# Earlier register loads for the expert tiles, and shorter distances in the routing chains of chunks 2 and 3

## The chip, the cores and the metric

The kernel runs on one core of one Trainium2 chip. The time is that of the device for one launch, in microseconds (us). Before the change it is 507.41 us, the median of three runs (506.35 to 508.54).

The engines are named as the profile names them: PE (TensorE; PEld is its weight load), DVE (VectorE), ACT (ScalarE), POOL (GpSimd) and SP (SyncE, which here only issues DMAs). Each engine works through its own list of instructions in order, and they wait for one another on semaphores.

## The reference, cut to what matters

```python
xn = layernorm(x)                                   # (2, 1024, 128), 2048 tokens
out = x + recurrence_block(xn) + attention_moe_block(xn)

# attention_moe_block
h = rmsnorm(x, g1);  c = h @ w_down                 # 16 heads of 4 elements
q, k, v = rope(c @ wq), rope(c @ wk), c @ wv
o = softmax(causal(q k^T / 2)) v
x = x + o @ w_up;  res = x
t = rmsnorm(x, g2)
probs = softmax(t @ router_w)                       # 8 experts
vals, idx = top_k(probs, 2);  w = vals / sum(vals)
y = sum over the 2 chosen experts e of w_e * ((silu(t @ w1[e]) * (t @ w3[e])) @ w2[e])
return res + y

# recurrence_block: h_t = a_t * h_(t-1) + z_t * g(x_t), both gates from xn @ W + b,
# then layernorm(xn + h) * gamma + beta
```

## The kernel before, in words

The 2048 tokens stand in four chunks of 512 (0 to 3; chunks 0 and 1 are one sequence, 2 and 3 the other). **Attention** is done in 16 units, one for a chunk and a group of four heads: units 12 to 15 belong to chunk 3. For each unit PE first fills score tiles (lines 1110, 1113 and 1115) whose row maxima DVE takes (`negm`, line 825). POOL splits the maxima (event `m`, lines 563 to 569), PE transposes the queries with them (`q2T`, line 1125) and then goes through the steps: a score product (line 1139), the exponential on ACT (line 685), for the four blocks on the diagonal a mask on POOL (line 578), and the product with the values (`pv`, line 1157). The fills of one unit stand between the steps of the unit before, so that DVE and ACT both have work. The last unit, 15, has no fills beside it.

After the last unit of a chunk comes its **routing chain** (function `post`): `oTT`, `up`, `rms2`, `tT`, `router`, then 19 small `gate` steps that find the two experts and their weights. They run on PE, ACT, DVE and POOL in turn. Tokens are routed in two parts: part 0 is chunks 0 to 2, part 1 is chunk 3. When the last chunk of a part has its gates, 16 `posd` steps on DVE compute each token's place in a table sorted by expert (the 13th, line 967, writes the indices; the last, line 977, the register values of the experts). Then POOL writes the rows to their places with indirect DMAs, `slots<-t_rows,idx` (event `disp`, line 616): 24 for part 0 and 8 for part 1. SP loads the table back (`xsload`, line 467); DVE waits for that load at the same event before it makes `yidx` (line 984).

The **expert loop** has 46 tiles of 128 rows: 31 of part 0, then 15 of part 1. For a tile PE transposes the rows (`mT`, line 1216), multiplies them with the two first matrices of the tile's expert (`mU`, the up product, line 1227), transposes the result of the gating (`mH`, line 1237) and multiplies with the third matrix (`mD`, line 1247). Between them stand ACT (lines 702, 710, 717) and DVE (`hid`, line 991, and `hidT`, line 997), and POOL writes the tile's rows out with an indirect DMA (`y_rows`, line 624). Which expert a tile has is known only at run time: PE reads the column offset into a register with a `value_load` right ahead of the up product. On PE a round of the loop is `mT` of tile i+1, `mU` of i, `mH` of i-1, `mD` of i-2. The recurrence (four times, once for a chunk; lines 1257 and 1264 on PE) stands between the tiles.

The **order** of all this is not worked out on the chip. The function `plan` gives every event a planned time from a table of numbers, sorts the events, and every engine takes its own instructions in that order. A planned time only sets the order: what an engine does is to wait for its semaphores at each instruction. The numbers of the routing chain are `POST_LAGS` (one row for each of chunks 0 to 2: distances of up, rms2, tT, router and the first gate from `oTT`, then the distance between gates), `LAST_POST_AT` and `LAST_LAGS` (the same for chunk 3) and `DISPATCH` (for each part: from the last gate to the first `posd`, between `posd` steps, from the first `posd` to the first write, between writes).

Of the kernel before, what the change touches and what calls it, by code (L numbers as in the profile page):

```python
# [25 lines left out]
EXPERTS, FF = 8, 256  # L26
# [4 lines left out]
EW = 3 * FF  # L31
# [4 lines left out]
SLOT_TILES = [(p, i) for p, count in enumerate(STILES) for i in range(count)]  # L36
# [3 lines left out]
POS_STEPS = 16  # L40
# [14 lines left out]
def steps_of(n):  # L55

    out = []
    for kt in range(TILES * (n % 2 + 1)):
# [16 lines left out]
POST_AT = [23.0, 10.59, 8.0]  # L75

POST_LAGS = [[2.3, 4.6, 7.37, 9.55, 11.61, 1.6], [2.3, 4.6, 7.37, 9.55, 11.61, 1.6],
             [2.3, 4.6, 7.37, 9.55, 11.61, 0.6]]
DISPATCH = [[1.0, 0.6, 8.0, 1.25], [0.6, 0.55, 8.0, 1.2]]

RECURRENCE = [0.0, 1.8, 3.2, 3.8, 4.5, 7.0, 10.0, 11.5, 15.0]
RECURRENCE_EVENTS = [("ak",), ("ah",), ("sigmoid", 1), ("sigmoid", 2), ("scan",), ("hT",), ("ystat",), ("yn",),
                     ("acc",)]
RECURRENCE_AT = [2.5, 17.0, 31.0, 45.0]
LAST_POST_AT = 6.03
LAST_LAGS = [1.28, 2.56, 6.4, 7.4, 9.21, 0.65]
TILE_US = 1.78
MOE_AT = 1.2
EARLY_U = [7.0, 3.5, 1.0]
# [13 lines left out]
def plan():  # L103
# [3 lines left out]
    def add(time, *event):  # L107
        items.append((time, len(items), event))
# [64 lines left out]
    for p, chunks in enumerate(PARTS):  # L173
        done = at + MOE_AT + TILE_US * sum(STILES[:p + 1]) + SLOT_LAGS[-1]
        for k, n in enumerate(chunks):
            add(done + 3.0 * k, "yload", n)
            add(done + 6.0 + 5.0 * k, "fin", n)
    post(add, NCH - 1, at + LAST_POST_AT, LAST_LAGS)
    items.sort(key=lambda i: (i[0], i[1]))
# [7 lines left out]
def post(add, n, at, lags):  # L187
# [6 lines left out]
    for p in part:  # L194
        first, each, disp, every = DISPATCH[p]
        last = at + gate + step * GATE_STEPS + first
# [25 lines left out]
def build(nc, x, W, b, gamma, beta, g1, g2, w_downT, wqkv, w_up, router_w, w_experts, rope, lower, counts, out):  # L222
# [6 lines left out]
    with ExitStack() as ctx:  # L229
# [76 lines left out]
        eoff = [sb(f"eoff{p}", [128, STILES[p]], i32) for p in range(2)]  # L306
# [44 lines left out]
        moe_loaded = sem("moe_loaded")  # L351
# [33 lines left out]
        pos_steps = sem("pos_steps")  # L385
# [665 lines left out]
        def _(pe):  # L1051
# [14 lines left out]
                    pe.wait_ge(misc_free, MISC[key])  # L1066

            expert = {}
            for event, *at in SCHEDULE:
                if event == "xT":  # L1070
                    n, = at
# [126 lines left out]
                elif event == "pos":  # L1198

                    p, = at  # L1200
# [7 lines left out]
                elif event == "mT":  # L1208
                    i, = at
                    p, li = SLOT_TILES[i]  # L1210
# [6 lines left out]
                elif event == "mU":  # L1217
                    i, = at
                    p, li = SLOT_TILES[i]
                    if li == 0:  # L1220
                        pe.wait_ge(moe_loaded, 16)
                        pe.wait_ge(pos_steps, POS_STEPS * (p + 1))
                    expert[i] = pe.value_load(eoff[p][0:1, li:li + 1], min_val=0, max_val=EW * (EXPERTS - 1))
                    pe.wait_ge(xt_ready, i + 1)
                    if i >= 3:
                        pe.wait_ge(hid_done, i - 2)
                    pe.matmul(hb[i % 3], xT[:, i % 3, :], w_all[:, bass.ds(expert[i], 2 * FF)], start=True, stop=True)\  # L1227
                        .then_inc(h_full, 1)
                elif event == "mH":
                    i, = at  # L1230
                    pe.wait_ge(hid_done, i + 1)
# [7 lines left out]
                elif event == "mD":  # L1239
                    i, = at  # L1240
# [82 lines left out]
```

## Time and profile before

| | |
|---|---|
| median of 3 runs | 507.41 us |
| the profiled execution | 509.05 us |
| its span in the trace | 507.3 us |
| mean granted TensorE clock | 0.947 of full speed |
| attention ends (last `pv` of unit 15) | 361.4 us |
| first tile of the expert loop on PE | 348.7 us |
| last write of the loop's results | 497.5 us |

Times of rows are from the start of the span. A row of the timeline has a start, the time it took, the engine, the line, and in brackets how long the engine had been idle and what ended that. The profiled execution lasts 1.75 us longer than its span, and 1.64 us longer than the median of the runs. An average share of a whole run says little here: attention is held by DVE, ACT and PE in turn, the expert loop by PE, and two stretches by POOL.

### The profile page before, as it was taken

How to read it: one execution, taken by the hardware profiler on the slowest of the kernel's cores; microseconds unless marked ns; L12 is line 12 of the kernel's file. 1: busy time of each engine (PE TensorE's matmuls, PEld its weight loads, DVE VectorE, ACT ScalarE, POOL GpSimd, SP SyncE). 2: the span in 40 equal slices, each digit the busy share in tenths (PEclk: the TensorE clock that was granted, in tenths of full speed). 3: DMA queues.
4: the chain of work that ended last, by engine and by line, in shares of the span. 5: the costliest groups of instructions: out<-in, count | busy, mean ns of one | idle time of the engine just before them, and what ended most of it. 6: DMA issues, size and time to landing. Idle time of an engine off the chain costs nothing.

```text
span 507.3 us, 7932 instructions
## 1 busy us (share of the span) xinstructions
PE 398.7 (79%) x2611; PEld 198.6 (39%) x2644; DVE 321.4 (63%) x641; ACT 259.8 (51%) x516; POOL 214.6 (42%) x312
## 2 busy tenths in 40 slices
PE   3474979899888988897798998977689779449890
PEld 1243444334434342554343433212256446235450
DVE  1848549887877957576998799600264776146451
ACT  2121835566466656764455666656535654414440
POOL 6514262222631314354123306781166367816652
PEclk9978989999999999999999999989987998959996
DMA  3052193000001000010000000116000001130432
GB/s 103 0 193 119 42 186 58 1 1 0 2 0 43 2 0 1 12 32 2 1 2 1 0 1 23 53 42 175 1 16 16 21 20 47 33 88 13 127 103 62
DMA packets 27030, 20.82 MB, mean 41 GB/s; under 512 B 3209, under 2 KB 25805, under 8 KB 26864
## 3 DMA queue, kind: packets, MB, share of 16 engines
q1 hardware_dynamic: 23248, 15.83, 12.0%
q0 software_dynamic: 2496, 4.24, 2.6%
q8 instruction: 23, 0.38, 0.3%
q10 hardware_dynamic: 1248, 0.26, 0.3%
q14 instruction: 15, 0.12, 0.1%
HBM read 9.87 MB, written 9.25 MB: 38 GB/s over the span
## 4 chain that ended last, share of the span: by engine, by line
PE 43%; DVE 20%; POOL 12%; ACT 11%; issue 8%; DMA 4%; SPq 0%; ACTq 0%; POOLq 0%; another core or an unknown queue 0%; DVEq 0%
PE pv L1157 10%; DVE negm L825 9%; PE s L1139 7%; ACT P L685 5%; PE s L1227 5%; POOL slots L616 4%; PE s L1113 4%; ACT qkT L665 2%; PE s L1110 2%; POOL y_rows L624 2%; PE pv L1247 2%; PE misc L1081 2%; PE s L1237 2%; PE s L1115 2%; POOL P L578 1%
## 5 line engine op out<-in xcount | busy, mean ns | idle before, releaser
L685 ACT ACTIVATE P<-s 128x512 f32<-128x512 f32 (+1 forms) x304 | 165.9, 574 | 106.0 <-PE s L1139 99.6
L825 DVE TENSOR_REDUCE negm<-s 128x1 f32<-128x640 f32 (+6 forms) x176 | 176.9, 1024 | 52.1 <-PE s L1115 50.5
L1139 PE MATMUL s<-q2T,kpad_words 128*128 128x512 bf16 (+3 forms) x367 | 102.3, 329 | 8.1 <-ACT P L685 5.2
L578 POOL TENSOR_SCALAR_AFFINE_SELECT P<-P 128x512 f32<-128x512 f32 x64 | 41.0, 642 | 120.4 <-ACT P L685 120.2
L1157 PE MATMUL pv<-P,vaug 128*32 128x512 f32 (+3 forms) x768 | 83.5, 507 | 8.4 <-POOL P L578 8.2
L1113 PE MATMUL s<-kpad_words,qkT 128*128 128x128 bf16 (+3 forms) x254 | 70.2, 310 | 6.6 <-DVE negm L825 5.0
L624 POOL DMA_INDIRECT y_rows<-ysb,yidx x46 | 48.6, 1056 | 52.5 <-ACT ysb L717 43.7
L1139 PEld LDWEIGHTS s<-q2T,kpad_words 128*128 128x128 bf16 x384 | 33.0, 99 | 74.5 <-ACT P L685 57.0
L1227 PE MATMUL s<-w_all,xT 128*128 x92 | 54.6, 678 | 5.1 <-DVE hid L991 2.3
L1115 PE MATMUL s<-msk,idh 128*128 128x128 bf16 x256 | 54.5, 226 | 1.0 <-DVE negm L825 0.9
L1110 PE MATMUL s<-kpad_words,qkT 128*128 128x512 bf16 x114 | 43.6, 382 | 11.0 <-DVE negm L825 9.9
L1237 PE MATMUL s<-idf,hid 128*128 128x128 f32 x92 | 19.4, 294 | 23.7 <-DVE hid L991 23.7
L616 POOL DMA_INDIRECT slots<-t_rows,idx x32 | 31.1, 972 | 10.0 <-issue 8.0
L1113 PEld LDWEIGHTS s<-kpad_words,qkT 128*128 128x128 bf16 x256 | 26.0, 102 | 23.3 <-issue 8.6
L997 DVE COPY hidT<-s 128x256 f32<-128x256 f32 x46 | 19.4, 421 | 24.4 <-PE s L1237 23.9
L717 ACT ACTIVATE ysb<-pv,xs 128x128 f32<-128x128 f32 x46 | 16.8, 365 | 32.1 <-PE pv L1247 31.5
L1115 PEld LDWEIGHTS s<-msk,idh 128*128 128x128 bf16 x256 | 26.0, 102 | 18.0 <-issue 0.9
L1237 PEld LDWEIGHTS s<-idf,hid 128*128 128x128 f32 x92 | 12.6, 150 | 51.8 <-DVE hid L991 37.6
L1247 PE MATMUL pv<-w_all,hidT 128*128 x184 | 30.7, 293 | 1.9 <-ACT ysb L717 1.9
L710 ACT ACTIVATE sl<-s 128x256 f32<-128x256 f32 x46 | 17.6, 382 | 26.1 <-PE s L1227 26.1
L1247 PEld LDWEIGHTS pv<-w_all,hidT 128*128 128x128 f32 x184 | 26.4, 205 | 4.0 <-issue 4.0
L1157 PEld LDWEIGHTS pv<-P,vaug 128*32 128x32 f32 x768 | 15.5, 108 | 27.7 <-issue 17.8
(190 smaller groups left out, 491.7 us busy)
## 6 DMA issues: line engine op xcount, KB each, us to landing
w_all<-in_w_experts SPq DMA_DIRECT2D x1, 3072.0 KB, 10.5
kpad_words<-qkT SPq DMA_DIRECT2D x16, 128.0 KB, 2.4
yg<-y_rows SPq DMA_DIRECT2D x8, 256.0 KB, 3.2
slots<-zrow SPq DMA_DIRECT2D x1, 2015.0 KB, 12.1
xs<-slots SPq DMA_DIRECT2D x3, 585.0 KB, 6.8
xin<-in_x SPq DMA_DIRECT2D x4, 256.0 KB, 4.6
out<-yg SPq DMA_DIRECT2D x4, 256.0 KB, 2.2
slots<-zrow SPq DMA_DIRECT2D x1, 975.0 KB, 16.6
```

What stands on the lines that cost most here:

```text
L578: pool.affine_select(out=tri, in_=tri, compare_op=ALU.is_ge, fill=0.0, base=0, pattern=[[0, GH], [1, 128]], channel_multiplier=-1).then_in ...
L616: pool.indirect_dma_start(slots[p], bass.IndirectOffsetOnAxis(ap=idx[p][:, c, tile:tile + 1], axis=0), t_rows[:, tile, c, :], None).then_i ...
L624: pool.indirect_dma_start(y_rows, bass.IndirectOffsetOnAxis(ap=yidx[p][:, li:li + 1], axis=0), ysb[:, i % YBUFS, :], None, bounds_check=2 ...
L685: act.activation(P[:, quad % 2, heads[0]:heads[-1] + 1, 0:w], s2[s % 2][:, 0:w * len(heads)].rearrange("p (j q) -> p j q", q=w), ACT.Exp, ...
L825: dve.tensor_reduce(negm[:, u % 2, t, heads[0]:heads[-1] + 1], src, axis=AX.X, op=ALU.max, negate=True).then_inc(s1_free, 1)
L1110: pe.matmul(s1[f % 2][:, base:base + CHUNK], q, kpad[KPART[n - 1]][:, GH * g + j, :], start=True, stop=True)
L1113: pe.matmul(s1[f % 2][:, base:base + own], q, kpad[KPART[n]][:, GH * g + j, 0:own], start=True, stop=False)
L1115: last = pe.matmul(s1[f % 2][:, base + own - 128:base + own], idh[:, :], msk[:, :], start=False, stop=True)
L1139: last = pe.matmul(s2[s % 2][:, w * i:w * (i + 1)], part[:, GH * g + j, 128 * (kt % TILES):128 * (kt % TILES + 1)], q2T[:, u % 2, CHUNK - ...
L1157: last = pe.matmul(pv[32 * j:32 * (j + 1), CHUNK - w:CHUNK], vaug[:, TILES * (n - n % 2) + kt, col:col + 32], P[:, quad % 2, j, 0:w], star ...
L1227: pe.matmul(hb[i % 3], xT[:, i % 3, :], w_all[:, bass.ds(expert[i], 2 * FF)], start=True, stop=True)\
L1247: last = pe.matmul(yp, hidT[:, i % 3, f, :], w_all[:, bass.ds(expert[i] + (2 * FF + 128 * f), 128)], start=(f == 0), stop=(f == 1))
```

## The change

On PE the `value_load` of tile i+1 (function `fetch`, with the two waits that the first tile of a part has) stands behind the up product of tile i, where the load of tile i stood ahead of its own product. The tables of the plan get smaller numbers for chunk 2, for chunk 3 and for both parts' `posd` steps and writes. Nothing that is computed changes.

```diff
 POST_LAGS = [[2.3, 4.6, 7.37, 9.55, 11.61, 1.6], [2.3, 4.6, 7.37, 9.55, 11.61, 1.6],
-             [2.3, 4.6, 7.37, 9.55, 11.61, 0.6]]
-DISPATCH = [[1.0, 0.6, 8.0, 1.25], [0.6, 0.55, 8.0, 1.2]]
+             [1.4, 2.8, 5.2, 7.2, 9.0, 0.45]]
+DISPATCH = [[0.8, 0.4, 5.6, 1.25], [0.6, 0.4, 5.6, 1.27]]
...
-LAST_POST_AT = 6.03
-LAST_LAGS = [1.28, 2.56, 6.4, 7.4, 9.21, 0.65]
+LAST_POST_AT = 4.5
+LAST_LAGS = [1.28, 2.56, 5.4, 6.6, 8.0, 0.4]
...
+            def fetch(i):
+
+                p, li = SLOT_TILES[i]
+                if li == 0:
+                    pe.wait_ge(moe_loaded, 16)
+                    pe.wait_ge(pos_steps, POS_STEPS * (p + 1))
+                expert[i] = pe.value_load(eoff[p][0:1, li:li + 1], min_val=0, max_val=EW * (EXPERTS - 1))
...
                 elif event == "mU":
                     i, = at
                     p, li = SLOT_TILES[i]
-                    if li == 0:
-                        pe.wait_ge(moe_loaded, 16)
-                        pe.wait_ge(pos_steps, POS_STEPS * (p + 1))
-                    expert[i] = pe.value_load(eoff[p][0:1, li:li + 1], min_val=0, max_val=EW * (EXPERTS - 1))
+                    if i == 0:
+                        fetch(0)
                     pe.wait_ge(xt_ready, i + 1)
                     if i >= 3:
                         pe.wait_ge(hid_done, i - 2)
                     pe.matmul(hb[i % 3], xT[:, i % 3, :], w_all[:, bass.ds(expert[i], 2 * FF)], start=True, stop=True)\
                         .then_inc(h_full, 1)
+                    if i + 1 < len(SLOT_TILES):
+                        fetch(i + 1)
```

The first place is POOL's list where the writes of part 0 begin, beside the masks of units 13 and 14. `slots<-t_rows,idx` is one of the 24 writes, `AFFINE_SELECT P<-P` a mask, and `CAST qst<-negm` the first of the four instructions that split the maxima. Before, up to the split for unit 15:

```order
L578 AFFINE_SELECT P<-P 128x4x128
L616 DMA slots<-t_rows,idx 3968x130
L578 AFFINE_SELECT P<-P 128x4x128
L616 DMA slots<-t_rows,idx 3968x130
L578 AFFINE_SELECT P<-P 128x4x128
L616 DMA slots<-t_rows,idx 3968x130 x13
L578 AFFINE_SELECT P<-P 128x4x128
L616 DMA slots<-t_rows,idx 3968x130
L563 CAST qst<-negm 128x4x4
```

After the change, from the first write on (the split here is that for unit 14; behind these rows come a mask, a write and the split for unit 15):

```order
L616 DMA slots<-t_rows,idx 3968x130 x4
L578 AFFINE_SELECT P<-P 128x4x128
L616 DMA slots<-t_rows,idx 3968x130
L563 CAST qst<-negm 128x4x4
L565 TENSOR_TENSOR mr<-negm,qst 128x16
L567 CAST qst<-mr 128x4x4
L569 TENSOR_TENSOR qst<-mr,qst 128x4x4
L616 DMA slots<-t_rows,idx 3968x130
L578 AFFINE_SELECT P<-P 128x4x128
L616 DMA slots<-t_rows,idx 3968x130 x2
L578 AFFINE_SELECT P<-P 128x4x128 x2
L616 DMA slots<-t_rows,idx 3968x130 x13
```

Between the first write and the split for unit 15 stand 16 writes and three masks before, and 22 writes, five masks and the split for unit 14 after. Five of the 24 writes stood behind the last mask of unit 14; none does after the change.

The second place is DVE's list, where the `posd` steps of part 0 stand between the maxima (`negm`) of units 14 and 15. `cnt<-A` (line 947) is the fifth of these steps and `CAST idx<-posw` the thirteenth. Before, from the fifth step on:

```order
L947 TENSOR_REDUCE cnt<-A 128x8
L949 SCALAR_TENSOR_TENSOR cnt<-ones_f,cnt 128x8
L951 TENSOR_TENSOR cnt<-cnt 128x8
L825 TENSOR_REDUCE negm<-s_1 128x1
L953 SCALAR_TENSOR_TENSOR cnt<-cnt,A 128x8
L956 TENSOR_TENSOR A<-A,cnt 128x96
L960 TENSOR_TENSOR mk<-mk,A 128x192
L825 TENSOR_REDUCE negm<-s_0 128x1
L963 TENSOR_REDUCE posw<-mk 128x24
L825 TENSOR_REDUCE negm<-s_1 128x1
L965 TENSOR_SCALAR posw<-posw 128x24
L967 CAST idx<-posw 128x24
```

After the change, from the fifth step to the thirteenth maximum of unit 14:

```order
L947 TENSOR_REDUCE cnt<-A 128x8
L949 SCALAR_TENSOR_TENSOR cnt<-ones_f,cnt 128x8
L825 TENSOR_REDUCE negm<-s_0 128x1
L951 TENSOR_TENSOR cnt<-cnt 128x8
L953 SCALAR_TENSOR_TENSOR cnt<-cnt,A 128x8
L956 TENSOR_TENSOR A<-A,cnt 128x96
L825 TENSOR_REDUCE negm<-s_1 128x1
L960 TENSOR_TENSOR mk<-mk,A 128x192
L963 TENSOR_REDUCE posw<-mk 128x24
L965 TENSOR_SCALAR posw<-posw 128x24
L967 CAST idx<-posw 128x24
L825 TENSOR_REDUCE negm<-s_0 128x1
```

Before, the thirteenth step comes after 18 maxima of units 14 and 15, after the change ahead of unit 14's thirteenth; the steps stand closer together. In the list for part 1 the same steps stand between the tiles of the expert loop: the index step comes behind `hid` of tile 18 before and of tile 12 after, and the wait for the loaded table (line 984) comes behind `hid` of tile 24 before and of tile 18 after. POOL's eight writes of part 1 begin behind the 17th `y_rows` before, behind the 11th after.

## Rows read from the trace of the kernel before

**Rows 1.** The page: the span, and busy time of each engine.

```profile
span 507.3 us, 7932 instructions
...
PE 398.7 (79%) x2611; PEld 198.6 (39%) x2644; DVE 321.4 (63%) x641; ACT 259.8 (51%) x516; POOL 214.6 (42%) x312
```

**Rows 2.** Timeline of POOL, 303 to 333 us: start, us, engine, line, what.

```profile
303.42 0.64 POOL L578 TENSOR_SCALAR_AFFINE_SELECT P<-P 128x512 f32<-128x512 f32 x1 [16.18 <-ACT P L685]
...
309.25 1.23 POOL L616 DMA_INDIRECT slots<-t_rows,idx  x1 [1.50 <-DVE idx L967]
...
311.32 0.98 POOL L616 DMA_INDIRECT slots<-t_rows,idx  x1 [0.18 <-issue]
...
313.13 0.97 POOL L616 DMA_INDIRECT slots<-t_rows,idx  x1 [0.17 <-issue]
314.41 0.96 POOL L616 DMA_INDIRECT slots<-t_rows,idx  x1 [0.30 <-issue]
...
329.28 0.64 POOL L578 TENSOR_SCALAR_AFFINE_SELECT P<-P 128x512 f32<-128x512 f32 x1
...
331.08 0.27 POOL L563 CAST qst<-negm 128x16 bf16<-128x16 f32 x1
...
332.43 1.01 POOL L616 DMA_INDIRECT slots<-t_rows,idx  x1
```

**Rows 3.** Busy us (instructions) of each engine in a stretch, granted clock, DMA.

```profile
288.00:327.60 39.60, 35.93 (x243) 13.58 (x246) 36.25 (x65) 26.05 (x47) 17.23 (x22) 1.00 0.07 23
```

**Rows 4.** Timeline of DVE, 298 to 309 us.

```profile
298.67 1.22 DVE L825 TENSOR_REDUCE negm<-s 128x1 f32<-128x1024 f32 x1
299.81 0.34 DVE L937 TENSOR_TENSOR_SCAN A<-ones_f,misc 128x96 f32<-128x96 f32 x1
...
308.15 0.18 DVE L967 CAST idx<-posw 128x24 uint32<-128x24 f32 x1
```

**Rows 5.** Timeline of PE, the products with the values, 311 to 335 us.

```profile
311.29 0.64 PE L1157 MATMUL pv<-P,vaug 128*32 128x256 f32 x8
...
330.07 1.06 PE L1157 MATMUL pv<-P,vaug 128*32 128x512 f32 x8 [1.04 <-POOL P L578]
...
334.25 1.44 PE L1157 MATMUL pv<-P,vaug 128*32 128x384 f32 x8 [1.48 <-POOL P L578]
```

**Rows 6.** Timeline of DVE: index step and table wait of part 1.

```profile
419.33 0.16 DVE L967 CAST idx<-posw 128x8 uint32<-128x8 f32 x1
...
449.26 0.17 DVE L984 TENSOR_SCALAR yidx<-xs 128x15 uint32<-128x15 f32 x1 [14.46 <-DMA xs<-slots]
```

**Rows 7.** Timeline of POOL: the first of part 1's writes.

```profile
421.55 0.96 POOL L616 DMA_INDIRECT slots<-t_rows,idx  x1 [0.30 <-issue]
```

**Rows 8.** Chain that ended last, 440 to 449 us: start, us, what.

```profile
440.99 2.28 DMA slots<-t_rows,idx
...
444.30 4.84 DMA xs<-slots
```

**Rows 9.** Timeline of PE in the expert loop, 462 to 476 us.

```profile
462.94 1.02 PE L1227 MATMUL s<-w_all,xT 128*128 x2
...
468.40 0.27 PE L1216 MATMUL s<-idf,xs 128*128 128x128 f32 x1
468.51 1.02 PE L1227 MATMUL s<-w_all,xT 128*128 x2
...
470.04 0.27 PE L1216 MATMUL s<-idf,xs 128*128 128x128 f32 x1
...
475.86 1.12 PE L1227 MATMUL s<-w_all,xT 128*128 x2
```

**Rows 10.** Timeline of PE: a gate product of the recurrence ahead of an up product.

```profile
389.87 1.02 PE L1257 MATMUL s<-xnT,W_sb 128*128 128x512 f32 x2
```

**Rows 11.** Timeline of the weight loads: up products of two tiles.

```profile
390.30 0.19 PEld L1227 LDWEIGHTS s<-w_all,xT 128*128 128x128 f32 x1 [0.24 <-issue]
...
397.10 0.30 PEld L1227 LDWEIGHTS s<-w_all,xT 128*128 128x128 f32 x2 [0.57 <-issue]
```

## The prediction

> **What bounds the kernel now.** I read the chain that ended last first, then the timelines of the engines it passes through, then the weight loads. The span is 507.3 us with PE busy for 79% of it [rows 1], but three stretches have limits of their own.
>
> Up to about 309 us DVE has hardly a gap: 36.25 us busy of 39.60 from 288 to 327.6 us, most of it row maxima [rows 3]. The 13 placement steps of part 0 that lead to the indices stand between them and end at 308.33 us [rows 4].
>
> From 309.25 us the chain runs through POOL. One write follows another after 1.265 us (0.96 busy, 0.30 issue), also where a mask of the attention is ready behind it, and a mask between two writes adds 0.55 us (311.32 to 313.13 less 1.265) [rows 2]. PE waits 1.04 us for a mask at 330.07 and 1.48 us for the next at 334.25, and the split for unit 15 begins at 331.08 [rows 2, 5]. Unit 15 can't start earlier, so the end of attention hangs on how far POOL has come with its writes.
>
> In the expert loop PE is the limit: between 462.94 and 475.86 us it goes through seven tiles, 1.846 us each, and where it is packed a tile takes 1.64 us (468.40 to 470.04) [rows 9]. The loop has one hole. The last write of part 1 is issued at 440.99 us and lands 2.28 us later, SP's loads end at 449.14, and DVE has stood at the table for 14.46 us, since 434.80 [rows 6, 8].
>
> **The change part by part. The writes of part 0.** DVE now has the 13 steps ahead of the thirteenth maximum of unit 14, which began at 298.67 us [rows 4]. The 13 steps took 299.81 to 308.33, 8.5 us with five maxima among them; without those (about 4.8 us, three of 1.14 net and two of 0.7) they are 3.7 us. DVE has no gap to put them in, so I put the end at 298.67 + 3.7 = 302.4 us, and the first write 0.92 us behind it as before: 303.3, that is 5.95 us earlier. But the split for unit 15 now has 22 writes ahead of it in place of 16: 6 x 1.265 = 7.6 us more. Two more masks are 1.1 us, and the split for unit 14, now behind the first write, takes 1.35 less 0.30 = 1.05 us [rows 2]. That is 9.75 us more work from a start 5.95 us earlier: the split for unit 15 begins 3.8 us later, at 334.9. The masks of unit 14 move with it, but for the last, ahead of which one write less stands. There is a second way to the same delay: the third mask of unit 13 comes behind eight writes, two masks and a split (12.0 us) and ends at 303.3 + 12.0 + 0.6 = 315.9, where PE took its product at 311.29 [rows 5]. It meets the first in unit 14. Nothing covers either, since PE takes steps in order and unit 15 has no fills beside it. What the earlier writes free at the end (the 24th ends some 4 us sooner) helps nobody: PE transposed the first tile without waiting for the table.
> I take +3.8 us. The bound below is 0: it takes the steps done at 298.7, all 3.7 us put into gaps that DVE has ahead of this stretch, where it waits for PE. The bound above is +6, with the steps 2 us later, since router and gates stand so close now that DVE and ACT wait for the chain's own latency.
>
> A rule that speaks against the change, and it is in no term: the first write took 1.23 us, the others 0.96, and DVE's two-input steps ran beside it [rows 2]. The Trainium skill, GPSIMD Engine Reference, Key points, says that POOL shares its SBUF interfaces with VectorE and contends with instructions that have two SBUF inputs. By it the three steps that follow the indices would stretch one write as before, and the trace agrees; were four writes stretched, the sum would be 0.8 us higher.
>
> **The writes of part 1.** The whole packet moves by six tiles: index step from behind tile 18 to behind tile 12, table wait from behind tile 24 to behind tile 18, first write from behind the 17th `y_rows` to behind the 11th. Where the hole stands costs nothing by itself, since the tiles that it held up then come behind it; only its length counts. DVE needs the same six tiles from index to table wait (419.49 to 434.80, 15.3 us). POOL has the same between first and last write: eight writes, five `y_rows` and one pair of recurrence events, 20.4 us (421.55 to 441.95) [rows 6 to 8]. Behind it come the same 7.2 us of two DMAs (441.95 to 449.14). One thing differs: before, the first write began 2.06 us after the index step, behind a `y_rows`; now the 11th `y_rows` should be out by then, and 0.9 us is left. So the hole shrinks by 1.2 us. Bounds: down by 7.3, to the DMAs' 7.2 alone, if POOL keeps up; up by 3, if POOL waits for the recurrence's norm inside the packet or the tiles ahead of the hole run faster than its writes.
>
> **The register loads.** An up product begins 0.11 us behind the start of its transpose when PE has work queued (468.40, 468.51), but its weight load comes 0.57 us after the load before it at 397.10, for "issue", and not for data [rows 9, 11]. That is the register read, seen when PE had caught up with its queue. Now it lies behind an up product that takes 1.02 to 1.12 us [rows 9]. A case of this kind is in the trace: the recurrence's product of the same length runs from 389.87, and the up product's weights, behind a register read, load at 390.30, in its second pass, on time [rows 10, 11]. So I count the read as hidden, and a tile falls towards 1.64 us. Ahead of the hole that buys little, as the hole's end is set by POOL. Behind it are 27 tiles: 27 x (1.846 - 1.64) = 5.6 us if all were like the seven. Some wait for the table's output, for the lower granted clock right behind the hole or for the recurrence, so I take three quarters, -4.2 us. Bounds: 0, if PE then waits for `hid` at the next instruction in place of it, and -6.
> The Trainium skill (Advanced Engine Details and Errata, Sequencer Loop) says that a control instruction runs in the sequencer while other engine instructions can be read and queued. By it alone the reads would cost nothing in either place, and the term would be 0; the 0.57 us gap shows that it is not so where the queue is empty.
>
> **Chunk 3's chain.** `up`, `tT` and the router product come one or two tiles earlier. PE still has to wait for POOL's `t_rows` behind `rms2`, now at an earlier tile; the chain's length is that of its instructions. 0, with 1 us either way.
>
> **The sum** against the profiled execution: 509.05 + 3.8 - 1.2 - 4.2 = 507.4, that is 1.6 us less. I take 1.9 less, for the 0.3 us that tiles ahead of the hole save before POOL limits them. The median is 1.64 us below that execution, and from its 507.41 the forecast is 505.5 us. What a measurement of this kernel can't tell from no change is about 0.5%, or 2.5 us.
>
> **The rivals.** *A, the writes shut in the masks and nothing pays.* Slower. The mechanism is the one of part 0, with the steps at 304.4 (+5.8), and the hole and the loop as they are (-1 together): 507.4 + 4.8 = 512.2. It decides once the first write comes later than 302: from there each us of it is a us at the end. For it speaks that DVE is 92% busy where 13 steps are squeezed in; against it that gaps ahead of the up products, like the 0.57 us at 397.10, are plain in the loop.
>
> *B, the registers were hidden anyway.* PE is held by the round trip over ACT and DVE, and mH waits where mU waited. Then 507.4 + 3.8 - 1.2 = 510.0. For it: several gaps of PE in the loop end with `hid`. Against it: in the seven tiles from 462.94 PE ran without a gap of that kind, and an up product and its `mH` lie a whole tile and another up product apart, over 2 us, for one pass over ACT and one over DVE.
>
> *C, the hole for chunk 3 closes.* If POOL is less crowded at the earlier tiles, its packet takes some 15 us and not 20.4, and the hole falls to 9 us: 507.4 + 3.8 - 5.4 - 4.2 = 501.6. For it: before tile 17 POOL had idle time at almost every tile. Against it: the packet itself has 17 instructions of 1 to 1.3 us, and the tiles' output comes in at its own pace beside them.
>
> *D, attention isn't delayed* (the steps fit DVE's gaps, bound 0): 505.5 - 3.8 = 501.7. It goes with C in the count.
>
> **How the numbers follow.** The forecast has 0.45 (its own range 502.5 to 508), A 0.17, B 0.15, C and D 0.23. Faster by over 0.5% (below 504.9): all of C and D and a little over a third of the forecast's, 0.40. Slower (above 509.9): A, half of B, 0.24. Within: 0.36. The range goes from 499.5 to 511.5; it takes in C, D, B and the near part of A, and leaves out the far ends of both sides.
>
> **What would show it.** Right: the first write of part 0 at 302 to 304 us; the split for unit 15 at 334 to 336 and the last product of unit 15 at 364 to 366 (361.4 before); DVE's wait at part 1's table at 12 to 15 us, some 11 us earlier in the trace; no `issue` gap ahead of the up product's weight load, and tiles of 1.65 to 1.75 us behind the hole. Wrong: attention ending at 361 to 362 (D), a wait for `hid` of 0.2 us or more at each `mH` (B), or a gap of "issue" that has moved from the up product to the product with `hid`, which would mean that the read isn't hidden behind a running product.

## The result and the profile after

The changed kernel takes 521.15 us (median of 4 runs, 519.78 to 521.60) and the kernel before 506.97 (4 runs, 506.35 to 508.54): a ratio of 1.0244, 95% interval 1.0198 to 1.0289, so 12.4 us slower. The quotient of these two medians is 1.0280, or 14.2 us; the ratio is given as it was recorded, and why it is lower isn't on record. Further down, the ratios leave out the slower executions that the kernel before has at times, and the medians don't. The forecast was 505.5 us, its range 499.5 to 511.5; sign, size and range are wrong. The profiled execution took 521.44 us. Its page:

```profile
span 519.7 us, 7932 instructions
...
PE 395.4 (76%) x2611; PEld 198.4 (38%) x2644; DVE 320.8 (62%) x641; ACT 259.5 (50%) x516; POOL 216.4 (42%) x312
```

The busy times are those of before within 4 us [rows 1]; the loss is idle time. Part 0's writes on POOL (start, us, what), which answer to [rows 2]:

```profile
304.11 1.23 POOL L616 DMA_INDIRECT slots<-t_rows,idx  x1 [15.48 <-DVE idx L967]
...
335.70 0.27 POOL L563 CAST qst<-negm 128x16 bf16<-128x16 f32 x1
```

The first write begins 5.1 us earlier, and the split for unit 15 4.6 us later: 31.6 us lie between them, where 21.8 did. But attention ends another 7.5 us later than that: the copy of unit 15's result comes at 373.59, where it came at 361.50. Timeline of DVE and PE behind it:

```profile
351.19 0.18 DVE L984 TENSOR_SCALAR yidx<-xs 128x31 uint32<-128x31 f32 x1 [17.75 <-DMA xs<-slots]
351.29 0.68 DVE L830 COPY pvs<-pv 128x512 f32<-128x512 f32 x1
...
352.12 1.94 PE L1166 MATMUL pv<-P,vaug 128*32 128x512 f32 x8 [6.66 <-DVE pvs L830]
...
373.59 0.69 DVE L830 COPY pvs<-pv 128x512 f32<-128x512 f32 x1 [17.58 <-PE pv L1166]
```

DVE stands at part 0's table for 17.75 us, and the copy of unit 14's result, which empties PE's accumulator, comes behind it. PE's first product of unit 15 with the values waits 6.66 us for that copy and then takes 1.94 us where such a product took 1.06 [rows 5], at half the granted clock. Before, the copy ran first, and DVE stood at the table later, when nothing was queued behind it that unit 15 needed:

```profile
339.78 0.69 DVE L830 COPY pvs<-pv 128x512 f32<-128x512 f32 x1 [12.22 <-PE pv L1157]
355.07 0.19 DVE L984 TENSOR_SCALAR yidx<-xs 128x31 uint32<-128x31 f32 x1 [14.60 <-DMA xs<-slots]
```

The chain of waits (start, us) shows what PE hangs on: a write, its landing, the loads, DVE's table, the copy.

```profile
338.91 2.32 DMA slots<-t_rows,idx
...
343.67 7.40 DMA xs<-slots
...
351.19 0.18 DVE yidx L984
351.38 0.61 DVE pvs L830
```

Part 1, answering to [rows 6]: the index step stands six tiles earlier, and the wait is 1.4 us shorter.

```profile
419.75 0.17 DVE L967 CAST idx<-posw 128x8 uint32<-128x8 f32 x1
...
449.67 0.17 DVE L984 TENSOR_SCALAR yidx<-xs 128x15 uint32<-128x15 f32 x1 [13.10 <-DMA xs<-slots]
```

The loop's tiles have the predicted shape where they are packed, 1.64 us apart [rows 9]:

```profile
455.01 0.27 PE L1225 MATMUL s<-idf,xs 128*128 128x128 f32 x1
455.12 1.02 PE L1234 MATMUL s<-w_all,xT 128*128 x2
456.65 0.27 PE L1225 MATMUL s<-idf,xs 128*128 128x128 f32 x1
```

And chunk 3's chain, DVE and PE, first after, then before (`t_rows` are the rows that `tT` on PE transposes, `lg` the logits of the router product):

```profile
382.59 1.09 DVE L1008 TENSOR_TENSOR rec<-rec 128x512 f32<-128x512 f32 x1
...
383.72 2.17 DVE L1013 TENSOR_TENSOR_SCAN rec<-rec 128x512 f32<-128x512 f32 x1
...
391.70 1.12 PE L1197 MATMUL misc<-idf,t_rows 128*128 128x128 f32 x4 [3.08 <-POOL t_rows L603]
...
396.50 0.19 DVE L862 COPY lg<-misc 128x32 f32<-128x32 f32 x1 [7.38 <-PE misc L1204]
```

```profile
369.82 0.69 DVE L1008 TENSOR_TENSOR rec<-rec 128x512 f32<-128x512 f32 x1 [0.92 <-ACT rec L743]
370.54 1.22 DVE L1013 TENSOR_TENSOR_SCAN rec<-rec 128x512 f32<-128x512 f32 x1
...
380.87 0.66 PE L1188 MATMUL misc<-idf,t_rows 128*128 128x128 f32 x4 [1.84 <-POOL t_rows L603]
...
384.21 0.19 DVE L862 COPY lg<-misc 128x32 f32<-128x32 f32 x1 [1.24 <-PE misc L1195]
```

PE asks for `t_rows` 3.08 us too early instead of 1.84, and DVE stands at the logits for 7.38 us instead of 1.24, with the copies and products of the next tiles behind it. This is no accident of one execution: the wait at the logits is 5.61 to 7.52 us in the six traces whose `tT`, router product and gates stand at the changed places (the changed kernel and, below, `a3_wait_behind`, `a4_chain3`, `c1_chain3_old_writes`, `c2_after_both_late` and `c3_chain3_wait_late`), and 0.42 to 1.37 us in the other fourteen.

### The profile page after: what moved, and what is told of

It is laid out like the page before. It is cut to its first block, busy times and chain, and to the rows that moved or that the text cites. A ratio compares the mean times of both kernels' runs of the same rounds, so it can differ in the third digit from the quotient of the medians.

```text
span 519.7 us, 7932 instructions
## 1 busy us (share of the span) xinstructions
PE 395.4 (76%) x2611; PEld 198.4 (38%) x2644; DVE 320.8 (62%) x641; ACT 259.5 (50%) x516; POOL 216.4 (42%) x312
## 4 chain that ended last, share of the span: by engine, by line
PE 37%; DVE 20%; POOL 15%; issue 10%; ACT 9%; DMA 6%; SPq 1%; ACTq 0%; POOLq 0%; DVEq 0%
PE pv L1166 9%; DVE negm L825 9%; PE s L1148 6%; POOL slots L616 5%; ACT P L685 5%; PE s L1122 4%; POOL y_rows L624 3%; PE s L1234 3%; DMA xs<-slots 2%; PE s L1119 2%; ACT qkT L665 2%; PE misc L1090 2%; POOL P L578 2%; PE s L1124 1%; PE pv L1256 1%
## 5 line engine op out<-in xcount | busy, mean ns | idle before, releaser
L1166 PE MATMUL pv<-P,vaug 128*32 128x512 f32 (+3 forms) x768 | 82.7, 502 | 17.6 <-POOL P L578 10.1
L624 POOL DMA_INDIRECT y_rows<-ysb,yidx x46 | 50.0, 1086 | 35.5 <-ACT ysb L717 24.4
L1234 PE MATMUL s<-w_all,xT 128*128 x92 | 50.9, 637 | 1.1 <-ACT xT L702 1.1
L1246 PEld LDWEIGHTS s<-idf,hid 128*128 128x128 f32 x92 | 11.8, 148 | 62.1 <-DVE hid L991 53.3
L710 ACT ACTIVATE sl<-s 128x256 f32<-128x256 f32 x46 | 17.6, 383 | 15.1 <-PE s L1234 15.1
```

The lines of the kernel that those rows point to most:

```text
L624: pool.indirect_dma_start(y_rows, bass.IndirectOffsetOnAxis(ap=yidx[p][:, li:li + 1], axis=0), ysb[:, i % YBUFS, :], None, bounds_check=2 ...
L1166: last = pe.matmul(pv[32 * j:32 * (j + 1), CHUNK - w:CHUNK], vaug[:, TILES * (n - n % 2) + kt, col:col + 32], P[:, quad % 2, j, 0:w], star ...
```

## The experiments

All were timed against the kernel before on the same chip. Its median moved from 507.0 to 510.7 us from one round of runs to the next, and on one chip from 507.02 to 508.53, so I compare ratios, and give the difference as ratio less 1 times 507.

| kernel | median us | ratio [95% interval] | us to before |
|---|---|---|---|
| changed | 521.15 | 1.0244 [1.0198, 1.0289] | +12.4 |
| a1_registers | 507.18 | 1.0015 [0.9976, 1.0053] | +0.8 |
| a2_chain2 | 518.87 | 1.0255 [1.0184, 1.0326] | +12.9 |
| a3_wait_behind | 511.50 | 1.0103 [1.0035, 1.0172] | +5.2 |
| a4_chain3 | 513.67 | 1.0161 [1.0100, 1.0222] | +8.2 |
| b1_wait_ahead | 524.39 | 1.0298 [1.0233, 1.0362] | +15.1 |
| b2_chain2_old_writes | 510.30 | 1.0011 [0.9978, 1.0044] | +0.6 |
| b3_wait_late | 497.59 | 0.9800 [0.9725, 0.9875] | -10.1 |
| b4_registers_wait_late | 498.62 | 0.9815 [0.9754, 0.9876] | -9.4 |
| c1_chain3_old_writes | 514.05 | 1.0118 [1.0032, 1.0204] | +6.0 |
| c2_after_both_late | 504.05 | 0.9895 [0.9803, 0.9988] | -5.3 |
| c3_chain3_wait_late | 503.61 | 0.9902 [0.9858, 0.9945] | -5.0 |
| c4_three_reads | 527.97 | 1.0366 [1.0281, 1.0451] | +18.6 |
| d1_three_reads_behind | 522.99 | 1.0274 [1.0175, 1.0374] | +13.9 |
| d2_norm_later | 496.00 | 0.9733 [0.9649, 0.9816] | -13.5 |
| d3_norm_later_registers | 494.23 | 0.9714 [0.9623, 0.9804] | -14.5 |
| d4_up_early | 497.28 | 0.9743 [0.9653, 0.9833] | -13.0 |
| e1_all_that_paid | 491.87 | 0.9703 [0.9657, 0.9750] | -15.1 |
| e2_one_read | 497.01 | 0.9777 [0.9734, 0.9820] | -11.3 |

**The parts alone.** `a1_registers`: the kernel before with `fetch` and its two calls.

> The kernel before with the register loads alone. Theory T (the read is seen only when PE has caught up, and an up product hides it): 2 to 4 us faster than before, 503 to 505, no issue gap ahead of the up products, tiles of 1.64 us where PE is packed, and a hole at part 1's table that is about 1 us longer than 14.46. Rival B (PE is held by the round trip over DVE anyway): within 1 us of before. Rival S (the slowdown comes from the reads): 10 us or more slower.

`a2_chain2`:

```diff
-             [2.3, 4.6, 7.37, 9.55, 11.61, 0.6]]
-DISPATCH = [[1.0, 0.6, 8.0, 1.25], [0.6, 0.55, 8.0, 1.2]]
+             [1.4, 2.8, 5.2, 7.2, 9.0, 0.45]]
+DISPATCH = [[0.8, 0.4, 5.6, 1.25], [0.6, 0.55, 8.0, 1.2]]
```

> The kernel before with the shorter distances of chunk 2 and part 0 alone. Theory T (POOL's writes ahead of the masks cost 4 to 5 us and DVE's wait for part 0's table, now ahead of the copy of unit 14's result, 7 to 8 more): 11 to 13 us slower than before, about 519, first write near 304, split for unit 15 near 335.7, PE waiting some 6.7 us for the copy, attention ending near 373.5. Rival (the loss is made in the expert loop by chunk 3's distances): less than 5 us slower.

`a4_chain3`: the kernel before with the changed kernel's `LAST_POST_AT`, `LAST_LAGS` and second row of `DISPATCH`.

> The kernel before with the shorter distances of chunk 3 and part 1 alone. Theory T: attention ends as before, at 361.4; DVE and PE wait longer for the router product in the first tiles (7.4 us on DVE in the changed kernel), the hole is 13 to 14 us long, and the time is 1 to 4 us above before, 508 to 511. Rival (the chain pays as it should, since the table comes earlier): 2 us or more below before.

The registers alone change nothing that can be measured, as rival B said; chunk 2 alone costs all of it (12.9 us), and its trace has the wait again: 17.72 us at the table, 5.98 us on PE. Chunk 3 alone costs 8.2 us, where the prediction had nothing and the expectation 1 to 4, although its hole is down to 11.85 us. The parts add to more than the whole, 21.9 for 12.4 us, and their intervals (2 to 3.6 us either way) don't explain all of that.

**The wait at part 0's table.** `a3_wait_behind` is the changed kernel, where the wait has an event and a planned time of its own:

```diff
         add(last + disp + every * 2 * PTILES[p], "xsload", p)
+        add(YIDX_AT[p] or last + disp + every * 2 * PTILES[p], "yidx", p)
...
-                elif event == "xsload":
+                elif event == "yidx":
```

with `YIDX_AT = [240.5, None]`, behind the copy of unit 14's result.

> The changed kernel, with DVE's wait for part 0's table (and the step behind it) moved behind the copy and the two steps of unit 14's output; nothing else moves. Theory T: PE's wait of 6.66 us goes, attention ends 7 to 8 us earlier, near 366, and the time falls by about 7 us, to 513 to 515; what is left against before is the 4 to 5 us of the masks and 2 to 3 in the expert loop. Rival (the late masks carry the whole loss, and DVE's wait lies beside them): 519 or more.

```profile
344.54 0.69 DVE L832 COPY pvs<-pv 128x512 f32<-128x512 f32 x1 [10.87 <-PE pv L1168]
...
351.77 0.19 DVE L986 TENSOR_SCALAR yidx<-xs 128x31 uint32<-128x31 f32 x1 [3.10 <-DMA xs<-slots]
...
366.21 0.69 DVE L832 COPY pvs<-pv 128x512 f32<-128x512 f32 x1 [14.26 <-PE pv L1168]
```

One instruction back in its place: 7.1 us of the 12.4 are gone (the ratios' difference, uncertain by 4 us either way; 9.7 by the medians), and attention ends 7.4 us earlier. `b1_wait_ahead` is the counterpart, the kernel before with `YIDX_AT = [232.15, None]` and nothing else.

> The kernel before, with one instruction's place changed: DVE's wait for part 0's table (with the small operation behind it) stands one place earlier, ahead of the copy of unit 14's result, as in the changed kernel; all distances are as before. Theory 1 (the wait ahead of the copy is the larger part of the loss): the table lands at about 355 us, the copy of unit 14's result, which ended at 339.8, can't come before it, and PE's first product of unit 15 with V moves from 341.5 to about 356. Attention ends some 13 us later, at 374 to 376 us, and the kernel takes 519 to 522 us. Theory 2 (the masks behind the writes are the loss, and the wait is cover that would have been there anyway): within 2 us of 507.

```profile
356.60 0.19 DVE L986 TENSOR_SCALAR yidx<-xs 128x31 uint32<-128x31 f32 x1 [26.47 <-DMA xs<-slots]
356.71 0.68 DVE L832 COPY pvs<-pv 128x512 f32<-128x512 f32 x1
...
357.54 1.94 PE L1159 MATMUL pv<-P,vaug 128*32 128x512 f32 x8 [13.78 <-DVE pvs L832]
```

The copy comes at 356.71 instead of 339.78, PE's wait of 13.78 us is the price, and the kernel pays 15.1. Attention ends at 379.95, some 4 us later than theory 1 had it, and the time is above its range, so the wait costs more than I had worked out, and theory 2 is out: the place alone makes a loss of this size. In the changed kernel it costs less, since the masks would hold the copy until 344.54 (`a3_wait_behind`) and the rows land earlier: 344.54 to 351.29 are 6.8 us.

`b2_chain2_old_writes` is `a2_chain2` with `[0.8, 0.4, 13.66, 1.25]`, so that writes, loads and wait keep their planned times.

> The kernel before, with chunk 2's routing chain at the shorter distances, but the row writes, the loads and DVE's wait for the table at the planned times of before (the distance from the indices to the first write is 13.66 in place of 8.0). Theory 1 (the loss is what the earlier places of writes and wait do): the order of the writes against masks, splits and the copy is that of before; the first write comes at 308 us or a little earlier, attention ends at 360 to 362 us, and the kernel takes 505.5 to 508 us. Theory 2 (DVE, 92% busy, pays for the 13 steps squeezed in between the maxima): attention ends 2 us or more later even so, and the kernel takes 509 us or more.

The indices were ready at 303.59 us and waited for their writes; the shorter lags cost 0.6 us, nothing measurable. In its trace, though, attention ended at 364.50, as theory 2 said, but it ended at 364.57 in `b3_wait_late` too, which is the kernel before up to there, where the profile before has 361.50. In the twelve traces in which the placement steps, writes, masks and waits of this stretch stand as before, with at most one read a tile, it ends at 360.91 to 365.43 us. Single executions lie over 4 us apart there, and a difference of a few us between two traces decides nothing.

**The hole in the loop.** `b3_wait_late` is the kernel before with `YIDX_AT = [None, 315.0]`: DVE's wait comes behind its `hid` of tile 31, the first tile of part 1.

> The kernel before, with DVE's wait for part 1's table six to seven tiles later, behind the product with the up half of tile 31, the first of part 1. Theory 1 (the hole in the expert loop is DVE standing at the table with hid of tiles 25 to 30 queued behind it): PE goes on through tile 30 while the rows land, the hole of 12.6 us on PE shrinks to 2 to 3 us, and the kernel takes 496 to 499 us. Theory 2 (the output writes of the first part on POOL and their DMAs set the end): the hole goes but the time comes back later, 503 us or more.

Table by stretch, `b3_wait_late`, then before (busy us of PE, PEld, DVE, ACT, POOL, granted clock, DMA share, GB/s):

```profile
440.00:460.00 20.00, 17.08 (x85) 10.70 (x86) 13.06 (x38) 9.90 (x29) 16.19 (x17) 1.00 0.27 76
```

```profile
440.00:460.00 20.00, 8.54 (x32) 5.70 (x33) 6.85 (x14) 3.64 (x11) 6.04 (x6) 0.66 0.25 70
```

The hole is gone altogether. The kernel is 10.1 us faster by ratio, 13.1 by the medians. The hole was never the transfer's: tiles 25 to 30 of part 0 were queued on DVE behind a table that only part 1's output asks for. `c2_after_both_late` is the changed kernel with both waits late (`[240.5, 315.0]`).

> The changed kernel, with DVE's wait for part 0's table behind the copy of unit 14's result and the wait for part 1's behind the product with the up half of tile 31. Theory 1 (the hole's price is DVE's wait alone and adds to what the rest of the change costs): a3_wait_behind less the 13 us that b3_wait_late gained, 497 to 500 us. Theory 2 (with the hole gone the writes' place is what pays, since the rows land 10 us before they are asked for): 494 to 497. Theory 3 (the masks' 4.6 us and chunk 3's 5 stay in full on top of b3_wait_late): 503 or more.

It stands 4.8 us above `b3_wait_late`: with both waits out of the way the rest of the change still costs. Its interval is 4.7 us either way, so that the three theories' ranges can't all be told apart. It stands beside `c3_chain3_wait_late` (below: -5.0 us against its -5.3), which has chunk 3's part of the change alone.

**Chunk 3.** `c1_chain3_old_writes` is the kernel before with the new `LAST_POST_AT` and `LAST_LAGS`, and 15.49 for 8.0 in `DISPATCH`, so that part 1's writes keep their place.

> The kernel before, with chunk 3's routing chain at the shorter distances up to the indices (start 4.5 for 6.03, the five lags and the step of the gates), but the row writes, the loads and DVE's wait for the table at the planned times of before. Theory 1 (the loss of a4, 5 to 7 us, comes from the chain: rms2's steps meet the recurrence's scan, tT on PE waits 3.09 us for POOL, DVE stands at the router's logits for 7.5 us and the clock falls): the same waits show near 380 us and the kernel takes 511 to 514 us. Theory 2 (it comes from the writes and the hole, six tiles earlier): no such loss, 506 to 509 us.

`c3_chain3_wait_late` is `a4_chain3` with the table wait of `b3_wait_late`.

> b3_wait_late with chunk 3's distances and part 1's writes as in the changed kernel. Theory 1 (chunk 3's shorter chain costs what it cost in a4, for its own waits near 380 us): b3_wait_late plus 5 us, 501 to 504 us. Theory 2 (the cost was that six more tiles stood behind the hole, which is gone): 496 to 499 us, as b3_wait_late.

Both cost about what the theory of the chain said (6.0 us; 5.1 above `b3_wait_late`, uncertain by 4.4 either way), so neither the writes nor the hole make it. `d4_up_early` moves only the first half of the chain, on `b3_wait_late`:

```diff
-LAST_POST_AT = 6.03
-LAST_LAGS = [1.28, 2.56, 6.4, 7.4, 9.21, 0.65]
+LAST_POST_AT = 4.5
+LAST_LAGS = [1.28, 2.56, 7.93, 8.93, 10.74, 0.65]
```

> b3_wait_late, with only the first half of chunk 3's chain earlier (its start 4.5 for 6.03: oTT, up and rms2 1.53 us earlier in the plan), while tT, the router product, the gates, the indices and the writes keep their planned times. Theory 1 (chunk 3's loss comes from PE's tT and DVE's logits copy asked for one or two tiles too early): as b3_wait_late's 497.6 or up to 1 us below. Theory 2 (it comes from the order of the first half, with rms2 behind scan on DVE): 500 or more.

DVE in `d4_up_early`, then in `c1_chain3_old_writes`:

```profile
375.56 2.17 DVE L1015 TENSOR_TENSOR_SCAN rec<-rec 128x512 f32<-128x512 f32 x1
377.66 0.66 DVE L856 TENSOR_REDUCE rs<-tTf 128x4 f32<-128x512 f32 x1
...
387.36 0.19 DVE L864 COPY lg<-misc 128x32 f32<-128x32 f32 x1 [0.42 <-PE misc L1197]
```

```profile
373.24 2.17 DVE L1013 TENSOR_TENSOR_SCAN rec<-rec 128x512 f32<-128x512 f32 x1
...
375.33 0.65 DVE L854 TENSOR_REDUCE rs<-tTf 128x4 f32<-128x512 f32 x1
...
384.24 0.19 DVE L862 COPY lg<-misc 128x32 f32<-128x32 f32 x1 [5.61 <-PE misc L1195]
```

Both have the slow scan ahead of the norm's reduction; only one stands at the logits for 5.61 us. So that order, which I had suspected, costs nothing that these runs can tell (`d4_up_early` is 2.9 us below `b3_wait_late` by ratio, within their intervals), and the loss lies in the half that `d4_up_early` leaves alone: the transpose on PE, the logits and what follows them, asked for before the chain can deliver. Which instruction of that half holds it was not separated.

**The registers.** `b4_registers_wait_late` is `b3_wait_late` with `fetch`.

> As b3_wait_late, and PE loads the next tile's register behind the current up product. Theory 1 (the registers pay once PE isn't stopped by the hole, some 0.1 us a tile over 46 tiles): 3 us or more below b3_wait_late. Theory 2 (what the register load gives, the wait for hid takes back, and POOL's output writes at one per 1.27 to 1.7 us limit the loop): within 1.5 us of it.

`c4_three_reads` and `d1_three_reads_behind` repeat the read twice more, ahead of the up product (on `b3_wait_late`) and behind it (on `b4_registers_wait_late`).

> b3_wait_late with each tile's expert register read three times in a row at the old place, ahead of the up product, in place of once. A size for the disputed cost. Theory 1 (PE's sequencer runs ahead of the array over the loop, so that a read at the old place is mostly covered): two more reads a tile cost little, below 3 us in all. Theory 2 (each read stands in PE's way in full, the 0.57 us seen in one place): 92 reads by 0.2 to 0.57 us, 15 us or more.

> b4_registers_wait_late with the next tile's register read three times in a row behind the up product, in place of once (c4_three_reads has the same three ahead of the product: 528 us, 0.31 us a read). Theory 1 (a read behind a running product is covered by it, 1.02 to 1.12 us for three reads of some 0.3): within 5 us of b4_registers_wait_late's 498.6. Theory 2 (a read stands in the way of PE's sequencer wherever it is): some 29 us more than that, 525 or more.

Two more reads cost 28.7 us ahead of the product, 0.62 a tile, and 23.3 us behind it, 0.51 a tile. They are means over unlike tiles: the up products of the first three tiles stand among the steps of unit 15, and from the copy of unit 14's result to that of unit 15's `c4_three_reads` takes 28.7 us where `b3_wait_late` takes 22.2, and `d1_three_reads_behind` 26.9 where `b4_registers_wait_late` takes 22.1. So some 6.5 and 4.8 us are lost in attention by three tiles, and about 0.5 and 0.4 us a tile in the other 43. The second misses both of its theories: I had taken a read at 0.3 us. PE in `d1_three_reads_behind`:

```profile
441.54 1.02 PE L1238 MATMUL s<-w_all,xT 128*128 x2
...
443.44 0.20 PEld L1250 LDWEIGHTS s<-idf,hid 128*128 128x128 f32 x2 [1.71 <-issue]
```

From the start of the product to the next weight load 1.90 us pass. If the reads start with the product, one takes 0.63 us, and the product's 1.02 us cover one in full and three not. `c4_three_reads` agrees: three reads ahead of the product leave PE idle for 2.02 us, which is 0.67 each, and one read left 0.57 [rows 11].

```profile
356.86 1.12 PE L1231 MATMUL s<-w_all,xT 128*128 x2 [2.02 <-issue]
```

The waits ahead of weight loads from 395 to 480 us (total, times, longest) show it for one read: first `b3_wait_late`, then `b4_registers_wait_late`, then `e2_one_read`.

```profile
PEld s L1239 <- DVE hid L993: 19.2, 22, 2.9
PEld s L1239 <- issue: 10.1, 36, 0.6
PEld s L1229 <- issue: 9.4, 21, 0.8
```

```profile
PEld s L1248 <- DVE hid L993: 33.7, 32, 4.5
PEld s L1248 <- issue: 3.7, 13, 0.6
...
PEld s L1236 <- issue: 0.8, 3, 0.3
```

```profile
PEld s L1239 <- DVE hid L993: 33.3, 33, 4.5
PEld s L1239 <- issue: 5.6, 19, 0.6
```

The gaps for "issue" fall by 15.0 us, and the waits for `hid` grow by 14.5: what was saved is taken back one for one. `e2_one_read` is `b3_wait_late` with `expert[i] = expert[0] if i else pe.value_load(...)`.

> b3_wait_late with the first tile's register used for all 46 tiles: 45 reads are left out, and the address steps ahead of the products that hang on them; all tiles use the first tile's expert. Theory 1 (the loop is held by hid's way over ACT, DVE and POOL's pace as soon as the reads are gone): 3 us or less below b3_wait_late's 497.6. Theory 2 (reads and address steps stand in PE's way in full, 0.3 us a read by c4_three_reads and some 0.2 for each of two address steps): 15 us or more below, 482 or less.

With one read for the whole loop, and the first tile's expert in all tiles, the kernel is at 0.9777, where `b3_wait_late` is at 0.9800: 1.2 us, uncertain by 4.4 either way. That is the ceiling of every edit of the reads: nothing that these runs can tell from zero. By the waits, PE isn't the loop's limit, as I had written before the change; `hid` is, over ACT and DVE and what stands between them there. One such thing is DVE's wait for POOL's norm, in `b3_wait_late` and in `b4_registers_wait_late`:

```profile
432.32 1.12 DVE L1035 TENSOR_SCALAR rec<-rec,ymv,yrs 128x128 f32<-128x128 f32 x4 [2.80 <-POOL yrs L634]
```

```profile
433.66 1.11 DVE L1035 TENSOR_SCALAR rec<-rec,ymv,yrs 128x128 f32<-128x128 f32 x4 [4.03 <-POOL yrs L634]
```

`d2_norm_later` and `d3_norm_later_registers` put it one tile later, without and with `fetch`:

```diff
-RECURRENCE = [0.0, 1.8, 3.2, 3.8, 4.5, 7.0, 10.0, 11.5, 15.0]
+RECURRENCE = [0.0, 1.8, 3.2, 3.8, 4.5, 7.0, 10.0, 13.3, 16.8]
```

> b3_wait_late, with the recurrence's yn and acc events one tile later for all four chunks (13.3 and 16.8 for 11.5 and 15.0), so that DVE reaches the norm of POOL one tile later. Theory 1 (DVE's wait for POOL's norm, 2.80 us at 432 in b3_wait_late, holds hid and so PE): a gain of 1.5 to 4 us, 493 to 496. Theory 2 (POOL's pace sets the stretch, and the wait shows elsewhere): within 1.5 us of b3_wait_late's 497.6.

> d2_norm_later with the register load behind the up product. Theory 1 (the registers' gain was taken back by DVE's wait for POOL's norm, 4.03 us in b4 for 2.80 in b3): 3 us or more below d2_norm_later, 489 to 493. Theory 2 (POOL's row transfers limit the loop in any order): within 1.5 us of d2_norm_later.

They are 3.4 and 4.4 us better than `b3_wait_late` by ratio, with intervals that overlap its own; between the two lies 1.0 us, not the 3 of theory 1, so nothing shows that this wait ate the registers' gain. `e1_all_that_paid` joins `d3_norm_later_registers` and `d4_up_early`'s two lines.

> The kernel before with all that paid: DVE's wait for part 1's table behind tile 31's product, the recurrence's norm one tile later, the first half of chunk 3's chain 1.53 us earlier, and the register load behind the up product. Theory: d3_norm_later_registers (494.2) less at most 1 us for the first half, 492.5 to 494.5, a ratio of 0.968 to 0.973 to the kernel before.

It takes 491.87 us (6 runs, 490.16 to 495.91), with the ratio in the expected range and the median 0.6 us below it, 3.0% less than the kernel before and 5.3% less than the changed one by the ratios (0.9703 / 1.0244 = 0.947).

## Why the prediction was wrong

**The writes of part 0.** For POOL and the masks it was right. Forecast: first write at 303.3, split for unit 15 at 334.9 us, 3.8 later; measured: 304.11 and 335.70. Since single traces differ, the better measure is over all: the split comes at 332.2 us (median of the twelve traces with the old order) and at 335.8 (of the four with the new one), 3.6 us later. The end of attention that it gave, 364 to 366, is that of `a3_wait_behind`, 366.21. One sum in it was off by 0.3: eight writes, two masks and a split are 12.3 us and not 12.0 (measured from the first write to the third mask of unit 13: 304.11 to 316.37). The step that failed, and the largest, is the sentence that what the earlier writes free at the end "helps nobody: PE transposed the first tile without waiting for the table". It asked who gains from the rows' earlier landing and not where DVE's own wait for them now stands. That wait is planned with the loads behind the 24th write, so 5.7 us less for the chain and 2.4 less up to the first write moved it from 240.21 to 232.15, past the copy of unit 14's result at 236.67. I had shown POOL's order and the thirteen steps of DVE's, and priced the queue behind part 1's wait, but not behind part 0's. The place of that wait is worth 7.1 us in the changed kernel and 15.1 alone. Rival A had the right sign with 4.8 us of the 12.4, but for the masks only; its mechanism is not the one that made the loss.

**The writes of part 1.** Forecast: a hole 1.2 us shorter; measured: 14.46 to 13.10 us, 1.4 (11.85 in `a4_chain3`). What I took as given was that the hole has to be there: I read its end (landing and loads) and not that its start was DVE's place in the order. That was no error of the sum, but it is the largest gain of all that I tried, 10.1 us for one number.

**The registers.** Forecast: 4.2 us less; measured: `a1_registers` +0.8 [-1.2, +2.7]. Half of the mechanism is as described: the read hides behind the product, and most of its gaps are gone (from 395 to 480 us 19.5 us of "issue" in `b3_wait_late`, 4.5 in `b4_registers_wait_late`). The step that failed is the one from seven packed tiles to 27: they showed PE at work without a wait, and I took that for PE as the limit. Rival B (PE is held by the way over ACT and DVE, and `mH` waits where `mU` waited) is what happened, and I had given it 0.15. The row that spoke for it was on hand: over the whole kernel before, weight loads waited 37.6 us for `hid`, in 28 waits, of which the hole made 13.5 us. After the change it is 53.3 us in 39. The other estimate in the prediction, that the reads cost nothing in either place, has the right size and the wrong reason: the gaps were there, and two more reads cost 28.7 us.

**Chunk 3's chain.** Forecast: 0, with 1 us either way, and no row for it. Measured: +8.2 alone, +6.0 with the old writes, +5.1 on `b3_wait_late`. This is the second step that failed. "PE still has to wait for POOL's `t_rows`, now at an earlier tile" was true, and priced wrong: an instruction that waits earlier in the order holds more work behind it. The wait at the logits grew from 1.24 to 7.38 us. Which instruction of the second half makes the loss stays open.

**The port rule.** The prediction cited the Trainium skill, GPSIMD Engine Reference, Key points, for the writes and left it out of the sum. Its reading of the first write doesn't hold: in `b2_chain2_old_writes` that write takes 1.23 us too, where DVE does nothing beside it but row maxima, which have one input, so the 1.23 us have another cause, which is open.

```profile
312.09 1.23 POOL L616 DMA_INDIRECT slots<-t_rows,idx  x1 [0.30 <-issue]
```

The trace of the changed kernel shows the contention at another place: beside POOL's two-input steps DVE's two-input step takes 1.09 us for 0.69 and the scan 2.17 for 1.22. The Trainium skill's page agrees with that: both steps have two inputs in SBUF. `d4_up_early`, which has the same two stretched steps, shows no loss by them at the end.

**The sum.** The changed kernel's 12.4 us are 7.1 for the wait ahead of the copy and 5.2 for the rest by `a3_wait_behind`. The rest should be the masks' 3.6 to 4.6 and chunk 3's 5 to 8, less 1.4 for the hole, which is 2 us or more above 5.2. Two pairs of runs speak for an overlap of these. `a3_wait_behind` is `a4_chain3` with the masks behind the writes and `fetch`, and stands 3.0 us below it; `c2_after_both_late` is `c3_chain3_wait_late` with the same, and stands 0.3 us below. Where chunk 3's part is in, the masks' delay adds nothing that shows in the time. Each difference is uncertain by 4.6 to 5.2 us either way, so this isn't proof, and no run has the masks' delay alone.

## What to carry to other kernels

When a wait moves with a chain, write down for each engine what now stands behind it, for the waits at the chain's end as much as for its steps: one in-order wait ahead of one copy cost 7.1 us, more than the rest of the change together (5.2). A wait belongs where its result is first used; moved there, the wait for part 1's table gave 10 us without touching a transfer. Before a gain is credited to an engine that is "packed" in a few tiles, sum the waits that end with its partner's output over the whole stretch, since what is saved may only make those longer; a run with the suspected cost left out gives the ceiling for the price of one run.

## What the runs showed of the hardware

- A register read by PE takes some 0.63 us where three stand in a row (1.90 us), counted from the start of the product ahead of them, whose 1.02 us cover the first. More reads cost only 0.25 to 0.31 us each in the end; I take it that part of them falls into time in which PE would have waited anyway.
- After PE had waited 6.66 us, and after 13.78, its next eight products took 1.94 us, for 1.06 ahead of such a wait. The granted clock (the figure after POOL's) stood at 0.50 in the changed kernel, the lower of the two levels, 1.2 GHz. So long a wait isn't needed: in `b3_wait_late` it stood at 0.50 from 338 to 344 us, and PE's longest wait in the 8 us before was 1.48 us. The changed kernel:

```profile
352.00:354.00 2.00, 1.88 (x9) 0.24 (x9) 0.00 (x0) 0.00 (x0) 0.00 (x0) 0.50 0.00 0
```

- DVE's two-input steps stretch beside POOL's (0.69 to 1.09 us, the scan 1.22 to 2.17). What they gain in length, 0.40 and 0.95 us, is a little less than the time for which POOL's step still ran when DVE's began: 0.55 us (POOL 382.10 to 383.14, DVE from 382.59) and 1.09 us (POOL 383.10 to 384.81, DVE from 383.72). The norm's reduction, which has one input, hardly stretches: it ran beside POOL's addition in the kernel before and took 0.69 us, and without it 0.65 in the changed one.
